# Two attention loops: heads mixed in pairs in two column groups, scores spread two per step, row loads split over two queues

**Profiler page.** One profiled execution on the slowest core, in us unless ns is written; L12 is line 12 of the kernel. 1 busy time (PEld: TensorE's weight loads), 2 busy tenths in 40 slices (PEclk: granted clock), 3 DMA queues, 4 the chain that ended last, 5 costly groups with the idle time before them and its releaser, 6 DMA issues. The chain is left out here.

```text
span 3377.8 us, 36616 instructions
## 1 busy us (share of the span) xinstructions
PE 1827.2 (54%) x9065; PEld 1213.6 (36%) x9065; DVE 2037.0 (60%) x5727; ACT 825.0 (24%) x1965; POOL 594.2 (18%) x671
## 2 busy tenths in 40 slices
PE   4757982954339988142762322222323775388760
PEld 4724551632226643041431212212222432266550
DVE  5745752335865652322339999999998136355652
ACT  1143431523003322110431120111212431133220
POOL 0002212031330000325000000000000004752516
PEclk6678996967559998575886666666666887699985
DMA  6535432101046613033118000000000110254432
GB/s 233 209 86 90 103 88 77 37 28 61 19 53 128 131 41 124 12 99 42 54 35 292 0 0 0 0 0 0 0 1 0 38 55 30 80 149 126 131 95 57
DMA packets 287679, 236.92 MB, mean 70 GB/s; under 512 B 71483, under 2 KB 264152, under 8 KB 285198
## 3 DMA queue, kind: packets, MB, share of 16 engines
q1 hardware_dynamic: 234254, 184.06, 18.7%
q10 hardware_dynamic: 39424, 24.41, 3.8%
q0 software_dynamic: 13824, 26.43, 3.1%
HBM read 145.14 MB, written 83.23 MB: 68 GB/s over the span
## 5 line engine op out<-in xcount | busy, mean ns | idle before, releaser
L1109 PE MATMUL a_pO<-a_prob,a_vrow 96*32 96x192 f32 x1024 | 214.6, 333 | 3.6 <-ACT a_prob L1177 3.5
L2076 PE MATMUL f3b_up<-f_w_up,f3b_xt 128*128 x540 | 180.7, 417 | 34.8 <-DVE f3b_xt L2129 27.7
L1218 DVE TENSOR_REDUCE a_peak<-a_pS 96x2 f32<-96x384 f32 x256 | 131.0, 550 | 113.6 <-PE a_pS L1068 60.1
L1177 ACT ACTIVATE a_prob<-a_pT 96x384 f32<-96x384 f32 x256 | 122.5, 486 | 186.0 <-PE a_pT L1098 176.2
L3668 POOL TENSOR_TENSOR hT<-f_y,hT 128x128 f32 (+1 forms) x24 | 10.9, 455 | 815.9 <-ACT f_y L3793 815.9
L2135 DVE TENSOR_TENSOR f3b_hidden<-f3b_up,f3b_first 128x128 f32<-128x128 f32 x270 | 78.7, 291 | 119.1 <-ACT f3b_first L2114 118.2
L2114 ACT ACTIVATE f3b_first<-f3b_up 128x128 f32<-128x128 f32 x270 | 75.0, 278 | 302.7 <-PE f3b_up L2076 298.9
L3820 DVE MATCH_REPLACE8 f_sel_proc<-f_top,f_sel_proc 128x256 f32<-128x256 f32 x360 | 144.8, 410 | 0.0
L3689 PE MATMUL f_turn<-cst,f_sel_proc 128*128 128x128 f32 x48 | 13.4, 434 | 229.6 <-DVE f_sel_proc L3847 229.6
L3813 DVE MAX8 f_top<-f_sel_proc 128x8 f32<-128x256 f32 x360 | 134.1, 415 | 0.0
L3689 PE MATMUL f_turn<-cst,f_sel_in 128*128 128x128 f32 x96 | 23.6, 427 | 197.4 <-DVE f_sel_in L3832 197.4
(11 more groups left out here) (605 smaller groups left out, 5231.5 us busy)
## 6 DMA issues: line engine op xcount, KB each, us to landing
tok_xin<-in_x_dram SPq DMA_DIRECT2D x16, 2048.0 KB
f_xs<-zeros SPq DMA_DIRECT2D x43, 512.0 KB, 4.7
f3b_x<-f_xs SPq DMA_DIRECT2D x270, 64.0 KB
f_ys<-f3b_y SPq DMA_DIRECT2D x270, 64.0 KB
a_qA<-parts ACTq DMA_DIRECT2D x112, 96.0 KB, 3.3
a_kA<-parts ACTq DMA_DIRECT2D x112, 96.0 KB, 3.1
a_final<-scratch SPq DMA_DIRECT2D x80, 96.0 KB, 2.1
scratch<-a_o SPq DMA_DIRECT2D x128, 48.0 KB, 2.7
```

The lines of the kernel that those rows point to most:

```text
L1109: last = pe.matmul(to, vrow[:, n % 2, half, h, :], prob[:, h % 2, half, :], start=(half == 0), stop=(half == 1))
L1177: act.activation(prob[:, h % 2, :, :], pT[:, h % 2, 0:2 * T].rearrange("p (a t) -> p a t", a=2), ACT.Exp, scale=scale).then_inc(exp_done, 1)
L1218: dve.tensor_reduce(peak[:, n % 2, :, h], pS[:, h % 2, 0:2 * T].rearrange("p (a t) -> p a t", a=2), AX, ALU.max).then_inc(max_done, 1)
L2076: pe.matmul(up[:, b % 2, 0:2 * F], xt[:, b % 2, :], w_up[:, :, :, :].rearrange("p e k f -> p (e k f)")[:, bass.ds(e * (2 * F), 2 * F)], st ...
```

**Starting point.**

| what | us |
|---|---|
| median of 3 runs | 3379.04 (3371.0 to 3385.19) |
| the profiled execution's own time | 3379.61 |
| its span in the profile | 3377.8 |
| TensorE busy | 1827.2 (54%) |
| VectorE busy | 2037.0 (60%) |
| ScalarE busy | 825.0 (24%) |
| GpSimd busy | 594.2 (18%) |
| `mix` (L1109), matmuls busy, 1024 instructions | 214.6 |
| first loop's exponentials to the hashed loop's last (L1177) | at 278.3 to 1226.4 |

**Computes.**

```python
# layer 0: multi-head attention
w = jnp.einsum('btc,bsc->bts', qh, kh)
w = jax.nn.softmax(w.astype(jnp.float32), axis=-1)
a = jnp.einsum('bts,bsc->btc', w, vh)
# layer 1: hashed attention, per head
dots = jnp.einsum('bcie,bcje->bcij', bq, bk) * D ** (-0.5)
dots = jnp.where(self_mask, SELF_ATTN_VALUE, dots)
attn = jax.nn.softmax(dots, axis=-1)
bo = jnp.einsum('bcij,bcje->bcie', attn, bvv)
```

**Patch.** TensorE's loop goes over four pairs of heads. Per step it makes the two next `shifted`, mixes a pair with the matmuls of its two heads alternating between their column groups, and makes two scores of batch n+2. All scores of batch 1 come ahead of the loop. `prob` has four buffers instead of two. In the hashed loop `load_t`, `load_v` and `load_final` (ten transfers a batch) go to GpSimd's queue, the others stay on SyncE's. VectorE's and ScalarE's orders follow. `load_a` runs one group further ahead.

```diff
-        prob = sb("prob", [HALF, 2, 2, T])
+        prob = sb("prob", [HALF, PROBS, 2, T])
...
+                for n in range(B):
+                    if n + 1 < B:
+                        load_t(pool, n + 1)
+                    if n + 2 < B:
+                        load_v(pool, n + 2)
+                    if n >= 2:
+                        load_final(pool, n - 2)
...
-            def mix(n, h):
-                if h == 0:
+            def mix(n, pair):
+                if pair == 0:
                     pe.wait_ge(v_copied, n + 1)
-                if h % 2 == 0:
-                    need(pe, o_copied, 4 * n + h // 2 + 1 - 2)
-                pe.wait_ge(exp_done, HEADS * n + h + 1)
-                to = pO[2 * HD * (h % 2):2 * HD * (h % 2) + 2 * HD, h // 2 % 2, 0:T]
+                need(pe, o_copied, 4 * n + pair + 1 - 2)
+                pe.wait_ge(exp_done, HEADS * n + 2 * pair + 2)
                 for half in range(2):
-                    last = pe.matmul(to, vrow[:, n % 2, half, h, :], prob[:, h % 2, half, :], start=(half == 0),
-                                     stop=(half == 1))
-                last.then_inc(weighted, 1)
+                    for h in (2 * pair, 2 * pair + 1):
+                        to = pO[2 * HD * (h % 2):2 * HD * (h % 2) + 2 * HD, pair % 2, 0:T]
+                        last = pe.matmul(to, vrow[:, n % 2, half, h, :], prob[:, h % PROBS, half, :], start=(half == 0),
+                                         stop=(half == 1), skip_group_check=True)
+                        if half == 1:
+                            last.then_inc(weighted, 1)
...
+            for h in range(6):
+                scores(1, h)
+            shifted(0, 0)
+            shifted(0, 1)
+            scores(1, 6)
+            scores(1, 7)
             for n in range(B):
                 more = n + 1 < B
-                shifted(n, 0)
-                for h in range(HEADS):
-                    if h + 1 < HEADS:
-                        shifted(n, h + 1)
...
+                after = n + 2 < B
+                for pair in range(HEADS // 2):
+                    if pair < 3:
+                        shifted(n, 2 * pair + 2)
+                        shifted(n, 2 * pair + 3)
+                    elif more:
+                        shifted(n + 1, 0)
+                        shifted(n + 1, 1)
+                    if more and pair == 0:
+                        values(n + 1)
+                    if more and pair == 2 and not local:
+                        own_spread(n + 1)
+                    mix(n, pair)
+                    if more and pair == 0:
+                        maxima(n + 1)
+                    if after:
+                        scores(n + 2, 2 * pair)
+                        scores(n + 2, 2 * pair + 1)
...
+                for pair in range(HEADS // 2):
+                    out(n, pair)
+                    if n + 2 < B:
+                        maxima(n + 2, 2 * pair)
+                        maxima(n + 2, 2 * pair + 1)
+                    if pair == 1 and n >= 2:
+                        divide(n - 2)
+                    if pair == 3 and local and n + 3 < B:
+                        by_head(n + 3)
```

More of the change, by code:

```diff
@@ L794, in attend @@
     A_RING = 4
+    PROBS = 4
     W = GROUP * T
@@ L838, in attend @@
         rows_set, v_moved, copied = (sem(n) for n in ("rows_set", "v_moved", "copied"))
+        t_first, v_first = sem("t_first"), [sem(f"v_first{u}") for u in range(2)]
         a_first, a_loaded = sem("a_first"), [sem(f"a_loaded{g}") for g in range(A_RING)]
@@ L889, in a_free, with v_ready, t_ready @@
                 need(eng, shifted_ready, HEADS * last)
+        def v_ready(eng, n):
+            if n < 2:
+                eng.wait_ge(v_first[n], 16)
+            else:
+                eng.wait_ge(v_loaded[n % 2], 16 * (n // 2))
+        def t_ready(eng, n):
+            if n == 0:
+                eng.wait_ge(t_first, 96)
+            else:
+                eng.wait_ge(t_loaded[n % 2], 96 * ((n + 1) // 2))
         def build(eng, u):
@@ L912, in build, with low, load_t @@
             own_half(qt[u]).then_inc(t_built[u], 1)
+        def low(which, n):
+            return parts[which, 2, :, T * n:T * n + T].rearrange(heads, d=HD)
+        def load_t(eng, n):
+            if local:
+                return
+            u = n % 2
+            landed = t_first if n == 0 else t_loaded[u]
+            need(eng, shifted_ready, HEADS * (n - 1))
+            eng.wait_ge(t_built[u], 1)
+            g = groups[:, T * n:T * n + T].rearrange("(h k c) t -> k c h t", h=HEADS, k=2)
+            for half in range(2):
+                eng.dma_start(qt[u][LOW_AT:ROWS, half, :, :], low(0, n)).then_inc(landed, 16)
+                eng.dma_start(qt[u][HALF:MAX_AT, half, :, :], g[0, 0:7]).then_inc(landed, 16)
+            eng.dma_start(kt[u][LOW_AT:ROWS, :, :], low(1, n)).then_inc(landed, 16)
+            eng.dma_start(kt[u][HALF:MAX_AT, :, :], g[1, 0:7]).then_inc(landed, 16)
@@ new lines, in load_v, with load_final @@
+        def load_v(eng, n):
+            u = n % 2
+            need(eng, v_moved if local else v_turned, n - 1)
+            src = v_all[:, T * n:T * n + T]
+            landed = v_first[n] if n < 2 else v_loaded[u]
+            if local:
+                eng.dma_start(v_raw[u][:, :, :], src.rearrange(heads, d=HD)).then_inc(landed, 16)
+            else:
+                eng.dma_start(vin[u][:, :], src).then_inc(landed, 16)
+        def load_final(eng, n):
+            u = n % 2
+            eng.wait_ge(o_stored[u], 64 * (n // 2 + 1))
+            need(eng, divided, n - 1)
+            for j, dram in enumerate((att, sums) if local else (att, sums, v_all)):
+                eng.dma_start(final[:, u, j, :], dram[:, T * n:T * n + T]).then_inc(final_loaded[u], 16)
@@ L914, in _ @@
         @block.sync
         def _(sp):
[L916 to L931, removed]
@@ L945, in load_s @@
                     sp.dma_start(ks[u][HALF:MAX_AT, half, :, :], g[1, 0:7]).then_inc(s_loaded[u], 16)
[L947 to L955, removed]
             def store_max(n):
@@ L979, in store_out @@
                         sp.dma_start(to, o32[u][rows, :, :]).then_inc(o_stored[u], 16)
[L981 to L987, removed]
             load_a(sp, 0, 0, 1, range(8))
-            load_v(0)
-            load_v(1)
+            load_v(sp, 0)
+            load_v(sp, 1)
             load_s(0)
-            load_t(0)
+            load_t(sp, 0)
             load_s(1)
@@ L997, in _ @@
             for n in range(B):
[L998 to L1005, removed]
+                if n + 3 < B:
+                    load_s(n + 3)
+                if local:
+                    if n + 2 < B:
+                        load_v(sp, n + 2)
                 if n + 1 < B:
@@ L1009, in _ @@
                     store_out(n - 1)
+                if local and n >= 2:
+                    load_final(sp, n - 2)
             store_out(B - 1)
-            load_final(B - 2)
-            load_final(B - 1)
+            if local:
+                load_final(sp, B - 2)
+                load_final(sp, B - 1)
         @block.gpsimd
@@ L1031, in _ @@
                 build(pool, 1)
+                for n in range(B):
[5 more added lines that the diff above has]
+                        load_final(pool, n - 2)
+                load_final(pool, B - 2)
+                load_final(pool, B - 1)
         @block.tensor
@@ L1040, in values @@
                 else:
-                    pe.wait_ge(v_loaded[u], 16 * (n // 2 + 1))
+                    v_ready(pe, n)
                 need(pe, v_copied, n)
@@ L1090, in shifted @@
                     else:
-                        pe.wait_ge(t_loaded[u], 96 * (n // 2 + 1))
+                        t_ready(pe, n)
                     pe.wait_ge(max_stored[u], (16 if local else 32) * (n // 2 + 1))
@@ L1124, in _ @@
             values(0)
+            for h in range(6):
[4 more added lines that the diff above has]
+            scores(1, 7)
             for n in range(B):
                 more = n + 1 < B
-                shifted(n, 0)
-                for h in range(HEADS):
-                    if h + 1 < HEADS:
-                        shifted(n, h + 1)
-                    if more and h == 0:
-                        values(n + 1)
[L1133 to L1137, removed]
-                        maxima(n + 1)
[L1139 to L1144, removed]
+                after = n + 2 < B
[7 more added lines that the diff above has]
+                    if more and pair == 0:
+                        values(n + 1)
+                    if more and pair == 2 and not local:
+                        own_spread(n + 1)
+                    mix(n, pair)
+                    if more and pair == 0:
+                        maxima(n + 1)
+                    if after:
+                        scores(n + 2, 2 * pair)
+                        scores(n + 2, 2 * pair + 1)
         @block.scalar
@@ L1150, in move @@
                 u = n % 2
```

(24 more changed lines are left out.)

**After the run.** Run time stayed within half a per cent, down by 0.37%.

The median fell from 3382.14 to 3367.95 us, over eleven runs of each: a ratio of 0.9963, interval 0.9951 to 0.9975. That is 0.4% faster, where 80 us (2.4%) had been forecast.

The account below looks back on a forecast made before the run. TensorE was taken to set the pace of both score loops. Gains of 35 us (first) and 53 us (hashed), less about 8 us for the lead-in, made 80 us less: 3300 us, range 3262 to 3345.

Parts of the forecast that it names:

- Two heads in two column groups run side by side: Mixing in both score loops: four mixes a batch instead of eight, 3.4 us a batch less; merely following each other, 27 us in all.
- First loop: a gain of 35 us, at 9.8 us a batch: First score loop: TensorE falls from about 12.0 to 8.0 us a batch, level with VectorE; ScalarE's pairwise hand-over adds waiting.
- The clock was read as given (0.99 and 0.97): TensorE's granted clock in the first and hashed loops before the change, stated beside its busy times.
- TensorE's wait for the cut maxima: Both score loops: finishing the scores of n+1 a batch earlier removes this wait, 0.5 to 0.8 us a batch.
- Hashed loop: 53 us of gain: Hashed score loop: TensorE falls from about 14.2 to 10.2 us a batch; 10.9 us a batch taken.
- The lead-in: Start of the loops: longer, with eight scores of batch 1 ahead, giving back about 8 us.
- GpSimd's queue as the strongest danger: Hashed loop: ten transfers at about 1 us just fit; at 17 us a batch, loop 272 us, kernel 3395 us.

**Why the prediction was wrong.**

The main cause: in the first attention loop the change made VectorE late, and this ate what the paired mixes gained. VectorE's division of an earlier batch was put between the maxima that TensorE waits for, and the rows that it divides were loaded only after the stores of the batch before. TensorE then waited up to 3.8 us in a batch, and ran behind each wait at the lower of its two clocks (1.2 instead of 2.4 GHz), so that the granted clock of the loop fell from 0.99 to 0.74 and a batch went from 12.9 to 13.9 us. With the rows loaded earlier and the division moved to where VectorE idles, and nothing else changed, a batch took 9.5 us at a clock of 1.00, the loop from its first maxima to its last 163.9 us instead of 225.0, and the kernel 3318.9 us instead of 3367.95. A second, smaller cause lies in the hashed loop, where a store lands too late for the new order (below).

- **Two heads in two column groups run side by side: right.** This was called the weakest step. Eight instructions of a pair take 0.84 us where four of one head had taken as long. With a score put between the two heads the pair no longer overlapped, the hashed loop's batch went from 10.1 back to 13.5 us and the kernel took 3406.19 us, 38 us more. The alternation of halves that the change has is not what does it: with one head's halves ahead of the other's the pair took 0.85 us and the kernel 3367.56 us.
- **First loop: a gain of 35 us, at 9.8 us a batch, was forecast; it lost 24.6 us between the first and the last batch.** This is the step that failed: it alone is 60 us off the forecast. The prediction compared sums of busy time, about 8 us of TensorE against 8 us of VectorE, and took 9.8 us with an allowance for ScalarE's hand-over. It did not look at where the division and its loads stood in VectorE's and SyncE's new orders, though both were in the change. With only the loads moved back ahead of the stores the loop took 204.4 us from its first maxima to its last, 20.6 us less, and the kernel 3342.16 us. Moving the division as well, 2.1 us of work where a step of TensorE's takes about 2, took the loop to 163.9 us, 40.5 us less again: it is the larger part. (The kernel's time shows only 23 us of that; the hashed loop and the stages behind it were 8 and 12 us longer than with the early loads alone, for a reason that is open.) The size of 9.8 us was right for a loop without this wait, in part by luck: a stretch that ends before the loop's last batch does was divided by sixteen, which gave 12.0 us a batch, 8.0 of them VectorE's, where a steady batch before took 12.9 us, 9.0 of them VectorE's.
- **The clock was read as given (0.99 and 0.97) and left out of the sum.** In the stretch from 340 to 430 us TensorE waited 12.8 us for the maxima, about 2 us a batch, and a batch took 4.4 us longer than with the waits removed (13.9 against 9.5). By estimate, from these numbers, about half of the loss is slower matmuls and not the wait: 0.37 us instead of 0.25 for a matmul of the transposed scores, 1.49 instead of 0.84 for a pair.
- **TensorE's wait for the cut maxima, 0.5 to 0.8 us a batch, was to go: right.** Its matmuls waited for them 7.3 us in the hashed loop before and 2.0 us after.
- **Hashed loop: 53 us of gain were forecast, at 10.9 us a batch; 25.8 us came.** The last batches are better than forecast, 10.0 us, but the mean from the first maxima to the last is 186.0 / 15 = 12.4 us. In the first eleven, seven intervals of 11.2 to 15.6 us stand among those of 10.1, and in each of the seven TensorE waited until the store of the next batch's cut maxima on SyncE's queue had landed, 14.5 us in all. This store took 5.4 to 7.7 us there and 1.9 to 3.4 us in the batches of 10.0 and 10.1 us, and the new order leaves 5.3 us from ScalarE's copy of the maxima to their use where the old one left 8.1 us. The prediction had no term for it. Behind the three longest of these waits, 2.9 to 3.1 us, the clock falls too: to 0.78 in the batch of 15.6 us from 1088 us on, against 1.00 in those of 10.1. Why the store lands so late there is open; the DMA engines are busy for 0.64 to 0.98 of these early batches and 0.41 to 0.50 of the late ones. Giving the loads back to SyncE's queue was not tried.
- **The lead-in was to give back 8 us: mis-sized and put down to the wrong work.** From the first copy of maxima to the first exponential it grew from 12.0 to 18.8 us and from 9.0 to 19.3, together 17 us. The eight scores ahead, which the prediction named, are hardly in it: with the 16 row transfers that ScalarE newly issues there, in each loop, moved into later batches the lead-in was 12.0 and 9.6 us. The kernel took 3369.64 us, the same, as the later batches lost what the lead-in gained.
- **GpSimd's queue as the strongest danger: mis-sized.** About 1 us a transfer had been taken from its gathers in another stage; ten plain transfers took 5.6 us, half of what a batch has. The queue that hurt was SyncE's.

The sum: between first and last maxima the two loops together gave 25.8 - 24.6 = 1 us, and the profiled executions differ by 8.2 us. The loops' last batches, which lie behind these maxima, ended 3.4 and 6.4 us sooner after them; ahead of the first loop and between the loops 7.5 us were lost, and behind the hashed loop 4.8 us were gained.

**What to carry to other kernels.**

When the engine that bounds a loop gets faster, walk through the new order of the engines that feed it, step by step, and ask of every long operation what it now stands in front of and when its data land, and of every result that goes through a transfer how much sooner it is now needed; sums of busy time can agree and the loop still be slower. An order that leaves a wait in every batch costs more than the wait, if TensorE's clock falls behind it: read the granted clock of the stage beside its busy time. Here the matmuls for two column groups overlapped when they simply followed each other, so that an existing loop may need no more than having them side by side.

**What was not expected of the hardware.**

With the loads moved earlier, VectorE's sum of two arrays in SBUF took 1.50 us instead of 0.36 in 12 of 16 batches, each time beside a copy of GpSimd's and ending about 0.2 us after it; in the last four, with no such copy running, it took 0.36 us. The Trainium skill, "SBUF — State Buffer", Who interferes with whom, says that a VectorE instruction with two SBUF inputs contends with a GpSimd instruction that reads SBUF. The trace agrees: the sum began at 422.84 us, 0.2 us after the copy, and both ended at 424.1 to 424.3 us.

That matmuls of two column groups overlap even when each head's halves stand together (0.85 us for eight instructions, against 0.84 when they alternate) was not expected either. Nor was it that short waits can lower the clock: with the early loads alone TensorE's longest wait in 340 to 430 us was 1.5 us, with seven in all, and the granted clock of that stretch was 0.80. In the hashed loop of the changed kernel single waits of 1.2 to 1.6 us left it at 1.00; what makes the difference was not tested.
